# Late key and query stacks through the score banks, first transfers signalled by head pair, fewer pauses

## The edit

- The late selections write to the score banks (`SCP`), both groups in one copy of 1,024 columns, at steps 11, 13, 16 and 18 instead of 14, 17, 21 and 23. They wait for the exponentials of the scores before (`p_done`), and the next `scores` wait for the copy (`late_used`); gate and up wait for it no more.
- The steps without an expert half are -1, 0, 1, 67, 70 instead of 1, 4, 13, 17, 22, 23, 72 (-5 only shifts the count by one).
- `q_in` has one semaphore per pair of heads, so the first `maxima` wait for two DMAs, not four.
- The first selection comes behind half 0 instead of half 1; late queries and keys are rounded at steps 5 and 12 instead of 9 and 14; `spread(2)` and `spread(3)` are placed at step 2 instead of 6; the late routing starts at step 11 instead of 9.
- The 17 unread products behind the arrival of x become 5, then 3 once the variance is there, then 3 once the shift is there. ScalarE rounds the second part of the attention weights before its first normalisation instead of behind it.

```diff
@@ -56,21 +56,21 @@
 PV_STEP = LAG + 4
 
 FIRST = -4
-PAUSES = (-5, 1, 4, 13, 17, 22, 23, 72)
+PAUSES = (-1, 0, 1, 67, 70)
 QM_SLOTS = 6
-FIRST_SELECTS = (1, 2)
+FIRST_SELECTS = (0, 2)
 FILL = 3
 FILL_STEPS = (-3, -2, -1)
 PROJECT_STEPS = (1, 2, 6, 7)
-ROUND_STEPS = (9, 14)
+ROUND_STEPS = (5, 12)
 GATED_FIRST = range(0, 200)
 WIDE_SLOTS = 4
 WARM = 16
-REWARM = 17
+REWARM = (5, 3, 3)
 ROUTE_PARTS = 8
 ROUTING = 14
 LATE_ROUTING = 20
-ROUTE_STEP = 9
+ROUTE_STEP = 11
 TAKEN = -3.0e38
 NEVER = 3.0e38
 SPLIT_LEAD = 3
@@ -78,10 +78,10 @@
 CHAIN = 10
 WEIGHT_LAG = 5
 DOWN_LAG = 6
-Y_STEP = 52
+Y_STEP = 53
 W_STEPS = (2, 30)
-SELECT_STEPS = (14, 17, 21, 23)
-SPREAD_STEP = 6
+SELECT_STEPS = (11, 13, 16, 18)
+SPREAD_STEP = 2
 CHUNKS = (0, 5, 11, KINDS)
 
 
@@ -181,11 +181,8 @@
         e -= CHUNK_WAIT
         return e if q % 2 == 0 and CHUNKS[2] <= e < KINDS else None
 
-    def halves_before(s, odd):
-        return sum(half(k) % 2 == odd and 0 <= half(k) < 2 * MU for k in range(FIRST, s))
-
-    def selects_by(q):
-        return sum(half(s) <= q if half(s) != NONE else halves_before(s, 0) + halves_before(s, 1) <= q for s in SELECT_STEPS)
+    def selects_by(s):
+        return sum(k <= s for k in SELECT_STEPS)
 
     LAST_Y = ("y", NT - 1)
     misc = {}
@@ -282,7 +279,7 @@
         rbias_in = sem("rbias_in")
         wo_in = sem("wo_in")
         qm_clear = sem("qm_clear")
-        q_in = [sem(f"q_in{n}") for n in range(AU // 2)]
+        q_in = [[sem(f"q_in{n}_{hp}") for hp in range(2)] for n in range(AU // 2)]
         sel_ready = sem("sel_ready")
         wa_in = sem("wa_in")
         bias_in = sem("bias_in")
@@ -381,7 +378,7 @@
                 b, f = divmod(n, GROUPS // 2)
                 i, j = divmod(b, NB)
                 if i:
-                    sp.wait_ge(late_used, 2 * f + 2)
+                    sp.wait_ge(late_used, f + 1)
                 else:
                     sp.wait_ge(sel_used, f + 1)
                 if n == 0:
@@ -390,7 +387,7 @@
                 u = 2 * (n % (QM_SLOTS // 2))
                 for h in range(GH):
                     r = slice(HSTACK * h, HSTACK * (h + 1))
-                    sp.dma_start(raw(QM[r, u:u + 2, h, :]), raw(QS[r, i, 2 * f:2 * f + 2, j * L:(j + 1) * L])).then_inc(q_in[n], 16)
+                    sp.dma_start(raw(QM[r, u:u + 2, h, :]), raw(QS[r, i, 2 * f:2 * f + 2, j * L:(j + 1) * L])).then_inc(q_in[n][h // 2], 16)
 
             def keep_weights(i):
                 sp.wait_ge(misc_used, misc["w", i] + 1)
@@ -578,24 +575,23 @@
             def select_late(k, s):
                 n, f = divmod(k, GROUPS // 2)
                 pe.wait_ge(qk2_done, 2 + n + 1)
-                wait(pe, a_done, halves_before(s, 0))
-                wait(pe, b_done, halves_before(s, 1))
-                wait(pe, late_used, 2 * k)
+                wait(pe, p_done, sum(LAG + 2 * a < s for a in range(AP)))
+                wait(pe, late_used, k)
                 for second in range(2):
-                    for e, bank in enumerate((GB, UB)):
-                        last = select_group(n, 2 * f + e, bank[:, :], second)
+                    for e in range(2):
+                        last = select_group(n, 2 * f + e, SCP[:, e * T:(e + 1) * T], second)
                 last.then_inc(late_selected, 1)
 
             def maxima(a):
                 u, hp = divmod(a, 2)
                 b, g = divmod(u, GROUPS)
                 i, j = divmod(b, NB)
-                if u % 2 == 0 and hp == 0:
-                    pe.wait_ge(q_in[u // 2], 16 * GH)
+                if u % 2 == 0:
+                    pe.wait_ge(q_in[u // 2][hp], 16 * GH // 2)
                 if i == 0:
                     pe.wait_ge(sel_used, 4)
                 elif hp == 0:
-                    pe.wait_ge(late_used, GROUPS + g + 1)
+                    pe.wait_ge(late_used, 2 + g // 2 + 1)
                 wait(pe, mx_used, a)
                 if hp == 0:
                     wait(pe, mt_used, u)
@@ -616,6 +612,7 @@
                     pe.wait_ge(mt_used, AU)
                 else:
                     wait(pe, p_done, a - 1 if a > AP - 3 else a)
+                    wait(pe, late_used, selects_by(LAG + 2 * a))
                 for kb in range(QB):
                     last = pe.matmul(score_bank(a)[:, kb * T:(kb + 1) * T], KS[0:ROWS, i, g, j * L + kb * P:j * L + (kb + 1) * P],
                                      QM[0:ROWS, u % QM_SLOTS, 2 * hp:2 * hp + 2, :], start=True, stop=True)
@@ -676,14 +673,12 @@
 
             def gate(m):
                 wait(pe, a_done, m)
-                wait(pe, late_used, 2 * selects_by(2 * m) - 1)
                 first(m, 0, GB, g_done)
 
             def up(m):
                 if m == 0:
                     pe.wait_ge(v_ready, 3)
                 wait(pe, b_done, m)
-                wait(pe, late_used, 2 * selects_by(2 * m + 1))
                 first(m, 1, UB, u_done)
 
             def down(m):
@@ -702,7 +697,11 @@
             warm(WARM, MB, V[:, 0:NA, :, :].rearrange("p a h c -> p (a h c)")[:, 0:P])
             for n in range(NT):
                 pe.wait_ge(x_in[n], 16)
-            warm(REWARM, MB, V[:, 0:NA, :, :].rearrange("p a h c -> p (a h c)")[:, 0:P])
+            warm(REWARM[0], MB, V[:, 0:NA, :, :].rearrange("p a h c -> p (a h c)")[:, 0:P])
+            pe.wait_ge(var_done, 1)
+            warm(REWARM[1], MB, V[:, 0:NA, :, :].rearrange("p a h c -> p (a h c)")[:, 0:P])
+            pe.wait_ge(shift_done, 1)
+            warm(REWARM[2], MB, V[:, 0:NA, :, :].rearrange("p a h c -> p (a h c)")[:, 0:P])
             pe.wait_ge(tab_in, 16)
             turn_x(0)
             turn_x(1)
@@ -793,11 +792,11 @@
             def keep_late_selected(k):
                 n, f = divmod(k, GROUPS // 2)
                 act.wait_ge(late_selected, k + 1)
-                for e, bank in enumerate((GB, UB)):
-                    if n:
-                        act.activation(KS[:, 1, 2 * f + e, :], bank[:, :], ACT.Identity, bias=tab[:, C_ONE:C_ONE + 1]).then_inc(late_used, 1)
-                    else:
-                        act.activation(QS[:, 1, 2 * f + e, :], bank[:, :], ACT.Copy).then_inc(late_used, 1)
+                place = (QS, KS)[n][:, 1, 2 * f:2 * f + 2, :].rearrange("p g t -> p (g t)")
+                if n:
+                    act.activation(place, SCP[:, :], ACT.Identity, bias=tab[:, C_ONE:C_ONE + 1]).then_inc(late_used, 1)
+                else:
+                    act.activation(place, SCP[:, :], ACT.Copy).then_inc(late_used, 1)
 
             def read(use, out, src, func=ACT.Copy, **kw):
                 act.wait_ge(misc_done, misc[use] + 1)
@@ -863,8 +862,8 @@
             act.activation(tmpb[:, :], var[:, :], ACT.Sqrt).then_inc(root_done, 1)
             act.wait_ge(wa_in, 16)
             round_wa(0)
+            round_wa(1)
             normalise(0)
-            round_wa(1)
             normalise(1)
             keep_x(0)
             keep_x(1)
```

## The program it belongs to

```python
xn = _layernorm(x)                                  # 32 x 256 tokens of width 128
# attention: 16 heads of 8, rotary q and k, softmax over 256 keys
scores = jnp.einsum('bqhd,bkhd->bhqk', q, k) / np.sqrt(hd)
attn = softmax(scores)
out = einsum('bhqk,bkhd->bqhd', attn, v).reshape(B, L, D) @ Wo.T + bo
# feed-forward: 32 experts of width 64, the top 4 per token (2 of 4 groups), and a shared one
hidden = silu(tokens @ gate_w) * (tokens @ up_w)
mixed = sum over the chosen experts of weight * (hidden @ down_w)
return x + attention(xn) + mixed + shared(xn)
```

## The kernel as it stood

| what | value |
|---|---|
| median of 3 runs | 184.75 us |
| profiled execution, its own time / its span | 183.58 us / 181.8 us |
| PE (TensorE matmul) busy | 167.1 us, 92% |
| VectorE, ScalarE, GpSimd busy | 110.4, 90.8, 75.5 us |
| chain that ended last, by engine | PE 74%, DMA 7%, DVE 6%, issue 5% |
| granted PE clock | 9 or more tenths in 39 of 40 slices, 6 tenths in the 16th |

### One profiled run, no edit

The page is one execution under the profiler, slowest core; times in us unless marked ns, Lnnn a source line. Parts: engine busy times, 40 slices in busy tenths (PEclk is TensorE's granted clock), DMA queues, the critical chain, the costliest instruction groups (busy, mean ns, idle before and its releaser), DMA issues.

```text
span 181.8 us, 3654 instructions; the slowest of 8 cores (179.5 to 181.8 us)
## 1 busy us (share of the span) xinstructions
PE 167.1 (92%) x980; PEld 111.8 (61%) x980; DVE 110.4 (61%) x245; ACT 90.8 (50%) x152; POOL 75.5 (42%) x75
## 2 busy tenths in 40 slices
PE   5999985799798959999999999999999999999992
PEld 5987854567354625566756656775675578556430
DVE  1637896788857562568655755875587566535121
ACT  0459684466753735556654534445445354355311
POOL 8436700759746305315829802233242222235200
PEclk9999999999999996999999999999999999999999
DMA  4859012074007993050065605602503920000001
GB/s 154 191 182 371 17 30 58 14 174 105 5 0 163 225 210 85 22 143 1 0 158 121 134 21 121 137 1 46 119 1 118 247 44 3 0 1 4 0 0 58
DMA packets 9986, 15.83 MB, mean 87 GB/s; under 512 B 1584, under 2 KB 4528, under 8 KB 9840
## 3 DMA queue, kind: packets, MB, share of 16 engines
q1 hardware_dynamic: 8720, 14.59, 32.5%
q10 hardware_dynamic: 1248, 1.02, 2.0%
HBM read 13.31 MB, written 0.66 MB: 77 GB/s over the span
## 4 chain that ended last, share of the span: by engine, by line
PE 74%; DMA 7%; DVE 6%; issue 5%; SPq 3%; ACT 3%; POOL 1%; DVEq 0%; ACTq 0%; POOLq 0%
PE y_bank L699 15%; PE misc_bank L635 7%; PE max_banks L604 7%; PE score_banks L620 6%; PE misc_bank L467 6%; DMA stage<-moe_w 6%; PE up_bank L471 4%; PE gate_bank L471 4%; PE up_bank L473 3%; PE gate_bank L473 3%; PE gate_bank L472 3%; PE up_bank L472 3%; DVE MX L1180 3%; PE misc_bank L647 2%; SPq L393 1%
## 5 line engine op out<-in xcount | busy, mean ns | idle before, releaser
L986 POOL TENSOR_TENSOR chain<-chain,WB 128x512 f32<-128x512 f32 x32 | 40.8, 1282 | 46.2 <-DVE chain L1219 46.2
L1219 DVE SCALAR_TENSOR_TENSOR chain<-chain,up_bank 128x512 f32<-128x512 f32 x34 | 23.3, 687 | 33.9 <-PE up_bank L473 33.7
L1180 DVE TENSOR_REDUCE MX<-max_banks 128x4 f32<-128x1024 f32 x32 | 39.0, 1219 | 4.0 <-PE max_banks L604 3.9
L843 ACT ACTIVATE chain<-gate_bank 128x512 f32<-128x512 f32 x34 | 20.3, 597 | 35.8 <-PE gate_bank L473 35.8
L699 PE MATMUL y_bank<-chain,wd 128*128 128x512 f32 x68 | 35.7, 609 | 0.0
L827 ACT ACTIVATE PT<-score_banks 128x1024 f32<-128x1024 f32 x30 | 30.6, 1020 | 1.5 <-PE score_banks L620 1.3
L1213 DVE SCALAR_TENSOR_TENSOR chain<-chain,gate_bank 128x512 f32<-128x512 f32 x34 | 23.4, 687 | 11.3 <-ACT chain L843 10.6
L604 PE MATMUL max_banks<-KS,QM 96*128 96x256 f32 x128 | 22.5, 299 | 2.2 <-DMA QM<-QS 1.7
L604 PEld LDWEIGHTS max_banks<-KS,QM 96*128 96x128 f32 x128 | 18.9, 193 | 8.4 <-issue 7.0
L620 PE MATMUL score_banks<-QM,KS 97*128 97x512 f32 x60 | 19.2, 402 | 0.0
L471 PE MATMUL up_bank<-xs,wm 128*128 128x512 f32 x34 | 18.8, 552 | 0.0
(11 more groups left out here) (193 smaller groups left out, 229.6 us busy)
## 6 DMA issues: line engine op xcount, KB each, us to landing
WB<-wide SPq DMA_DIRECT2D x32, 256.0 KB, 4.8
stage<-moe_w SPq DMA_DIRECT2D x2, 768.0 KB, 8.0
QM<-QS SPq DMA_DIRECT2D x32, 48.0 KB
wd<-moe_w SPq DMA_DIRECT2D x1, 1088.0 KB, 8.0
WB<-moe_w SPq DMA_DIRECT2D x1, 640.0 KB, 9.3
y<-x_all SPq DMA_DIRECT2D x4, 128.0 KB, 1.7
PT<-attn_w SPq DMA_DIRECT2D x1, 336.0 KB, 5.7
x_all<-x SPq DMA_DIRECT2D x1, 256.0 KB, 3.8
```

The costliest lines, as they stand in the source:

```text
L986: pool.tensor_tensor(chain[:, m % CHAIN, :], chain[:, m % CHAIN, :], WB[:, w % WIDE_SLOTS, r % 2, :], ALU.mult).then_inc(c_done, 1)
L1180: v.tensor_reduce(MX[:, u % 2, 2 * hp:2 * hp + 2, :], MXP[:, :].rearrange("p (h q c) -> p h q c", h=2, q=QB), AX.X, ALU.max, negate=True). ...
L1219: v.scalar_tensor_tensor(ch, ch, 0.5, UB[:, :], ALU.mult, ALU.mult).then_inc(b_done, 1)
```

## Forecast, written ahead of the run

PE never stops from about 76 us, so the gain must come earlier and from the end's order. Terms 1.0 + 1.2 + 1.5 + 0.5 - 0.4 = 3.8 us off 184.75 give 180.95, predicted as 181.0 us, range 178.8 to 183.4.

## Timing with the edit

The edit saved 3.7% of the run time.

The kernel takes 177.27 us (median of 4 runs, 176.84 to 178.03) where it took 184.77 us beside it: the ratio is 0.9631, with a 95% interval of 0.958 to 0.9681. That is faster, as forecast, but by 7.5 us and not by 3.8, and it lies under the range. The ratios in this text and its counts over several executions leave out those in which a die ran disturbed, the medians of the time don't.

The account below looks back on a forecast made before the run.

Parts of the forecast that it names:

- the first 76 us: Before PE's unbroken stretch: the gain must come from here and from the order at the end.
- The start: Transposes behind the unread products: with 6 fewer, PE is free when the data is; 1.2 us gained, 1.0 counted.
- The first maxima: Their 1.7 us wait for query DMAs mostly goes with two signals and an earlier first selection; 1.2 us counted.
- The selections: Late selections' waits for bank and copy, 3.0 us: 1.5 gained, as steps 11 and 13 keep a 1.0 us copy.
- The third chunk: Weights' 1.7 us stop plus 1.8 us low clock: load and expert 11 both two steps earlier, only 0.5 us gained.
- The way to a slower kernel: At the third weights chunk: stop grows some 4 us, longer low clock behind, eating all gains; 185.6 us, chance 0.07.
- The end: Last down products come before the last output projection, whose waits are then bare: 0.4 us lost.

## Afterwards

### Why the prediction was right in its direction and wrong in its size

**The main cause of the outcome.** The late key and query stacks left the gate and up banks, and with it the steps could be drawn together and the third chunk of weights loaded earlier. With this part alone put back (banks, pauses and steps), and the start left as it is after the change, the kernel takes 0.9932 of the time before (183.3 us), and with everything changed 0.9631 (177.3 us). So 5.5 us of about 7 hang on this part. It takes PE's stops away, and with them most of the stretches at half clock that followed. On the slowest core PE stands 2.9 us less; it is also busy 3.1 us less, of which 1.4 us is unread products left out and 1.7 us is the clock, which was at 0.70 and 0.88 in two stretches of 4 us before and is at 1.00 there after. None of its pieces can be left out: with the old banks at the new steps the kernel takes 188.9 us, with the rounding left late 187.4, with the old pauses 180.3.

**Where it acts.** The prediction put the gain into the first 76 us, with PE full from there on. The trace bears it out: from 76 us PE had no wait until the last 10 us before the change, and every stop that went lay ahead of it.

**The start, counted at 1.0 us.** On the slowest cores the transposes start 1.4 us earlier (12.33 to 10.94 us), but that is in part luck, for the start scatters from 9.8 to 12.6 us between cores. With the 17 products in one lot the transposes start at 11.9 us in the mean of 16 cores, with three lots at 11.2 us in the mean of 48: 0.7 us. With the old lot and the old rounding order put back the kernel takes 178.7 us, 1.4 us more than after, with executions that overlap. The mechanism was right, and the size fits within the scatter.

**The first maxima, counted at 1.2 us.** Before the change they came 16.6 us behind the first transpose, after it 14.4 us on most cores: 2.2 us. The prediction gave all of this to the signals and the first selection, and gave the pauses moved at the start nothing. With the old pauses put back the distance is 15.7 us, with the signals put back it is 16.3. So the signals alone were worth 0.9 us, and 1.3 us more came when the pauses went too. On the slowest pair of cores it was 1.65 us. With one signal for four transfers put back, and the first selection a half later, the kernel takes 179.6 us, 2.3 us more, and four of eight cores had a stretch at half clock behind the stop, though not the slowest.

**The selections, counted at 1.5 of 3.0 us.** Two waits of 0.4 us are left of the 3.0 us, so 2.2 us were gained in waits alone. The prediction left 1.5 us standing for two copies of 1.0 us each; it overlooked that a gate product of 0.7 us lies between the selection and the scores. With the old pauses put back alone, that product falls away in one step, PE waits 1.28 us instead of 0.4, and the kernel takes 180.3 us.

**The third chunk, counted at 0.5 of 3.5 us: the step that failed.** It set the two steps by which the load starts earlier against the two by which the weights are wanted earlier, and let the low clock stay. The first half held on the slowest core, where the load starts 5.4 us earlier and the stop is 1.9 us as it was 1.7; but there too the 1.7 us of clock came back, so the term was 1.5 us. On most of the others the stop went as well: before the change seven of eight cores stood 1.0 to 1.7 us for this key copy, after it five have no such wait and two wait 0.6 and 1.0 us. The clock fell on none ahead of the end, although it had fallen on two cores here and on three more at the selections.

On the slowest cores the terms then come out at 1.4 + 1.65 + 2.2 + 1.5 - 0.9 = 5.85 us of the 6.0 us between their spans, where the prediction had 3.8. The third chunk is 1.0 us of the 2 us between them, more than any other. The prediction took only the one slice of low clock that the slowest core's page shows. It should have asked on how many cores, and behind how many stops, that loss is drawn: the time is that of the slowest of eight, and in each of 15 executions before the change the slowest core was one with a stretch of low clock. The loss isn't in the time in full, though: among cores of these executions the median span is 180.7 us with one stretch and 179.9 without.

**The way to a slower kernel.** It exists, though the load has to come late for it. With the late queries and keys rounded at the old steps, and all else as after, the load starts at 58.2 us and not at 51.4, PE stands 4.6 us, each core loses 1.7 to 5.1 us of clock, and the kernel takes 187.4 us. The forecast for it was 185.6 us.

**The end, counted at 0.4 us lost.** PE waits 0.8 us for the attention's output before its projection, where it waited 0.8 us for the last expert output. From the end of PE's last matmul to the end of the span it is 3.6 us and not 2.7 (175.8 - 172.2, 181.8 - 179.1). The loss was there, at 0.9 us more than twice as large as counted.

**Adding terms.** The sum treated the parts as if they added. Put back one at a time in the kernel after, the signals and the unread products cost 1.5% and 0.9% of the time before; made alone in the kernel before, both bring 0.7% together (0.7% give or take 0.5 against 2.4% give or take 1.4, so only just apart). About 1 us of it is shown: the signals move the first maxima by 1.9 us with the new pauses and by 0.9 us with the old ones. The rest stays open. More low clock is not the reason: with the two parts made alone the median execution had five cores with a low stretch, and before the change seven.

The Trainium skill, in TensorE: Matmul & The Clock Gate, section "HAM oscillation — how this bites in real kernels", tells of a kernel in which every wait for data brings PE back to 1.2 GHz, and reckons the loss as half of the slow time. The trace agrees: with the rounding left late the granted clock is 0.50 over a whole stretch of 4 us, which is the lower level, and half of the stretch is lost. That section gives DMA waits of about 3 to 5 us for its kernel. Here the falls followed far shorter stops: 1.28 us for a query copy with the old pauses put back, and 0.5 and 0.9 us at a selection before the change.

The Trainium skill, in PSUM — Partial Sum Buffer, section "Summary: rules for kernel authors", says to read PSUM from another bank, or at least another quadrant, than the one a matmul is writing. That is what the score banks allowed: the gate product runs while ScalarE copies 1,024 columns, and the wait is 0.4 us, where the gate bank had to be idle for 0.9 us before the selection or 0.9 us behind it.

### What to carry to other kernels

Where PE is nearly full, a stop costs its length and may cost a stretch at half clock behind it. Count both for each stop, look at every core and not only at the slowest, and expect the loss in the time when that is the slowest core's and most cores have it. Where the start scatters between cores by more than the gain looked for, measure from one event to another on the same core. A small result that is passed between engines belongs in a bank that nobody wants soon, with a product that doesn't need it placed behind it; the same copy stood bare for 1.28 us or hid but for 0.4 us by that alone. When steps are drawn together, move up what the later steps will ask for: with the rounding left where it was, the same change is a loss of 1.7%.

### What the runs showed of the hardware

The clock falls come in like portions. In every profile the low clock ahead of the end cost a core nothing, 1.7 us or a multiple of it (1.7, 3.4, 5.1, 6.9 and 8.6 us were seen), whatever the stop before it had been: 1.28 us with the old pauses put back, 1.9 to 2.1 us at the first maxima with one signal for four transfers, 4.6 us at the third chunk with the rounding left late.

The same stop doesn't bring it on each core. Before the change every core has the selections' stops, and the clock fell behind them on three, and behind the third chunk on two others. With the banks alone put back, cores with the same instructions ended 8.3 us apart (180.1 and 188.4 us), and in another execution 7.2 us (180.0 and 187.2 us). For four of the cores the clock's loss was worked out in the first of these: 1.7 us on two, 6.9 and 8.6 us on the others, and their spans less this loss lie within 1.4 us. What decides it on a core is not shown by these runs.
